# A fused macaron block on one core: squaring on GpSimd and adding the squares up on TensorE in the two ternary feed-forward stages

## The chip, the cores and the metric

One core of a Trainium2 chip runs the whole program. The time is the device time of one execution in microseconds, and lower is better. A core has five engines with queues of their own: TensorE (PE; its weight loads are shown as PEld), VectorE (DVE), ScalarE (ACT), GpSimd (POOL) and SyncE (SP). Each runs its instructions in the order of the program, and they meet only through semaphores.

## What is computed

The reference runs six sub-blocks on x of shape (2, 1024, 128), float32, that is 2048 tokens of width 128:

```python
x = x + 0.5 * _L0_ffn_ref(_layernorm(x), ...)     # mixture of experts
x = x + _L0_attn_ref(_layernorm(x), ...)          # windowed attention
x = x + 0.5 * _L0_ffn_ref(_layernorm(x), ...)
x = x + 0.5 * _L1_ffn_ref(_layernorm(x), ...)     # ternary feed-forward, "ter0"
x = x + _L1_attn_ref(_layernorm(x), ...)          # selective scan (Mamba)
x = x + 0.5 * _L1_ffn_ref(_layernorm(x), ...)     # ternary feed-forward, "ter1"
```

The change touches the ternary feed-forward alone. It is two linear layers with weights of -1, 0 and 1 with a gelu between them, and each layer divides its input by that input's root mean square over the features:

```python
rms = jnp.sqrt(jnp.sum(x * x, axis=-1, keepdims=True)) / jnp.sqrt(d)
x_norm = x / (rms + EPS)
h = gelu(_ternary_linear(x, w_up)); return _ternary_linear(h, w_down)
```

The second layer's division is made after its matmul: the kernel needs, for each token, the sum of the squares of its 512 hidden values h.

## The kernel before

The 2048 tokens are cut into four chunks of 512 (NC = 4, CH = 512); a chunk is four tiles of 128 tokens (TPC = 4). The hidden width of 512 is four blocks of 128 partitions (KB = 4), so hT, the hidden values transposed, is 128 partitions x 4 blocks x 512 tokens. hT, hsq (the squares) and ssum (their sum over the four blocks) are pieces of one large tile, and the profile calls all of them `rows`. The PSUM banks are called `bk`.

`Ffn` objects moe0, moe1, ter0 and ter1 share the functions below. For a ternary stage, a chunk c goes as follows.

- TensorE, `ffn_tensor`: `up(c)` is four matmuls of 128x128 weights by 512 tokens (L445), `token_sums(c - 1)` finishes the chunk before (L468: four matmuls, each with 128 columns of ssum as its weights and one column of ones moving, into psG), then the transposes of the next chunk's normalized input (L426), and `down(c)`, sixteen matmuls of 128x128 (L456) into psD. After the last chunk `token_sums(NC - 1)` stands alone, and the next stage's first projection (L841) is queued behind it.
- ScalarE, `ffn_scalar`: four gelus (L496, bank to hT), four squares (L502, hT to hsq), then the copy of the next transposed input to SBUF (L488).
- GpSimd, `ffn_pool`: blocks 0 and 1 added, blocks 2 and 3 added (L409), and the two results added into ssum (L413). Behind that in its queue stand the layer norm's `root` of a later chunk (L286, L289, L293) and `ffn_root(c)` (L417), a power of 0.5 on 128x4 values. `ffn_pool(c + 1)` is queued behind `ffn_root(c)`.
- VectorE, `ffn_vector`: layer norms of later chunks (`advance_two`: `second` is L267 to L279, `first` is L254 and L258), then `rms(c)` (L377 reads psG, then a wait for `ffn_root`, L379, L380), then `update(c)` (L388, four instructions that add the result to x).

So there is one loop of dependences from chunk to chunk: `token_sums(c)` on TensorE, L377 on VectorE, `ffn_root(c)` on GpSimd, and then `ffn_pool(c + 1)`, which stands behind it. The semaphores are f.h (gelu done), f.hsq (squares done), f.sq, f.ssum, f.ssq (token sums done), f.gsum (L377 done) and f.rms (L417 done). `ones` is a 128x128 tile of ones. Every float32 matmul is two records in the trace.

Of the kernel before, what the change touches and what calls it, by code (L numbers as in the profile page):

```python
# [7 lines left out]
ALU = mybir.AluOpType  # L8
ACT = mybir.ActivationFunctionType
AX = mybir.AxisListType  # L10

P = 128
# [8 lines left out]
def macaron_kernel(nc, x_in, w_qkvT, w_outT, b_out, Wg, w1, w2, in_wT, in_b, conv_w, conv_b,  # L21
# [8 lines left out]
    KB = DFF // P  # L30
# [13 lines left out]
    with ExitStack() as ctx:  # L44
        def sb(name, shape, dt=F32):
            return ctx.enter_context(nc.sbuf_tensor(name, shape, dt))
# [26 lines left out]
        identb = sb("identb", [P, P], BF16)  # L73
        ones = sb("ones", [P, P])
        qmask = sb("qmask", [P, HPG])
        sel = sb("sel", [KS3, NS, P], BF16)
        diagD = sb("diagD", [P, HV, P])
        minusb = sb("minusb", [4 * NS, 4 * NS], BF16)
# [325 lines left out]
                    ternary_weights(dve, c - 2)  # L404

        def ffn_pool(pool, f, c):
            for k in range(0, KB, 2):
                pool.wait_ge(f.hsq, c * KB + k + 2)
                nc.gpsimd.tensor_tensor(hsq[:, k, :], hsq[:, k, :], hsq[:, k + 1, :], ALU.add).then_inc(f.sq, 1)  # L409
            pool.wait_ge(f.sq, 2 * c + 2)  # L410
            if c > 0:
                pool.wait_ge(f.ssq, c)
            nc.gpsimd.tensor_tensor(ssum[:, :], hsq[:, 0, :], hsq[:, 2, :], ALU.add).then_inc(f.ssum, 1)  # L413

        def ffn_root(pool, f, c):
            pool.wait_ge(f.gsum, c + 1)
# [12 lines left out]
        def ffn_tensor(pe, f, following, psG_free, psD_free):  # L429
# [28 lines left out]
                                                skip_group_check=True)  # L458
                last.then_inc(f.down, 1)

            def token_sums(c):
                pe.wait_ge(f.ssum, c + 1)
                if c > 0:
                    pe.wait_ge(f.gsum, c)
                elif psG_free:
                    pe.wait_ge(*psG_free)
                for i in range(TPC):
                    last = nc.tensor.matmul(psG[:, i:i + 1], ssum[:, i * P:(i + 1) * P], ones[:, 0:1],  # L468
                                            start=True, stop=True)
                last.then_inc(f.ssq, 1)  # L470

            for c in range(NC):
                up(c)
                if f.ternary and c > 0:
                    token_sums(c - 1)
                if c + 1 < NC:
                    transposes(pe, f.ln, f.xT, c + 1)
                elif following:
                    following(pe)
                down(c)  # L480
            if f.ternary:
                token_sums(NC - 1)

# [6 lines left out]
        def ffn_scalar(act, f, following):  # L490
            if f.ternary:
                nc.scalar.preload_act_table(f.func)
            for c in range(NC):
                for k in range(KB):
                    act.wait_ge(f.up, c * KB + k + 1)
                    nc.scalar.activation(hT[:, k, :], bank[k][:, :], f.func).then_inc(f.h, 1)  # L496
                if f.ternary:
                    if c > 0:
                        act.wait_ge(f.ssum, c)
                    for k in range(KB):  # L500
                        act.wait_ge(f.h, c * KB + k + 1)
                        nc.scalar.activation(hsq[:, k, :], hT[:, k, :], ACT.Square).then_inc(f.hsq, 1)  # L502
                if c + 1 < NC:
                    copy_xT(act, f.ln, f.xT, c + 1, (f.up, (c + 1) * KB))
                elif following:
                    following(act)
                if not f.ternary:
                    act.wait_ge(f.topd, c + 1)
                    nc.scalar.activation(tope[:, :, :], topd[:, :, :], ACT.Exp).then_inc(f.tope, 1)

# [842 lines left out]
        def _(pool):  # L1353
# [36 lines left out]
            for c in range(2):  # L1390
                n_at.root(pool, c)
            attn_bias(pool, 0)
            link(nc.gpsimd.memset(xdbc[0][:, :], 1.0))
            link(nc.gpsimd.memset(minusb[:, :], 0.0))
            select(minusb[:, :], ALU.not_equal, -1.0, 0, [[-1, 4 * NS]], 1)
# [122 lines left out]
```

## Time and profile before

| | us |
|---|---|
| median of three runs | 594.12 (593.37 to 595.23) |
| the profiled execution | 593.37 |
| its span on the core | 591.6 |
| ter0, from the first L445 to the end of its last L468 | 237.57 to 276.05 |
| ter1, from the first L445 to the end of its last L468 | 550.26 to 586.06 |

| engine | busy | share of the span |
|---|---|---|
| PE | 493.6 | 83% |
| VectorE | 464.7 | 79% |
| GpSimd | 320.1 | 54% |
| ScalarE | 276.1 | 47% |

Times of an instruction are measured from the start of the span. The difference of 1.8 us between span and time lies around the program. In the timeline a row is a run of like instructions: start, length from the first start to the last end, engine, line, operation, output and inputs, count, and in brackets how long the engine sat idle before and who released it.

### The profile page before, as it was taken

To read this page: it belongs to the slowest core of one execution; us is meant where nothing else is said; L and a number is where in the kernel's file an instruction comes from. 1 tells how busy PE (TensorE), PEld (TensorE's weight loads), DVE (VectorE), ACT (ScalarE), POOL (GpSimd) and SP (SyncE) were. 2 spreads that over 40 slices of the span, in tenths; PEclk is the share of its full clock that TensorE was granted. 3 is DMA by queue.
4 is the path that set the end of the run, shared out by engine and by line. 5 is a ranking of instruction groups with operands and counts; after the bars stand their busy time and mean duration, and the time that the engine had idled before them with its cause. 6 is when DMAs were issued, how large, how long until landed. Compare 5 with 4: busy or idle time off the path is not lost.

```text
span 591.6 us, 10116 instructions
## 1 busy us (share of the span) xinstructions
PE 493.6 (83%) x3866; PEld 297.1 (50%) x3866; DVE 464.7 (79%) x902; ACT 276.1 (47%) x423; POOL 320.1 (54%) x232
## 2 busy tenths in 40 slices
PE   4997989999999999997894887686778768788995
PEld 2774677677777687665321232232223223235674
DVE  4579678587578457766977899999989998998752
ACT  1333665655555334644687472354235324330652
POOL 3147211203000102475104888999999999998573
PEclk9998999999889699998976799889879887999998
DMA  7000000000000000000056632344444333300011
GB/s 205 2 0 2 3 2 2 2 3 4 1 2 4 1 0 2 1 1 1 0 197 254 276 143 99 138 190 162 192 164 191 143 142 142 142 0 2 2 32 40
DMA packets 12322, 42.74 MB, mean 72 GB/s; under 512 B 2857, under 2 KB 8754, under 8 KB 10226
## 3 DMA queue, kind: packets, MB, share of 16 engines
q1 hardware_dynamic: 11458, 41.56, 18.4%
q8 instruction: 31, 0.51, 0.4%
q10 hardware_dynamic: 816, 0.53, 0.3%
q14 instruction: 17, 0.14, 0.1%
HBM read 40.78 MB, written 1.31 MB: 71 GB/s over the span
## 4 chain that ended last, share of the span: by engine, by line
PE 43%; DVE 17%; issue 17%; POOL 16%; ACT 7%; DMA 1%; POOLq 0%; DVEq 0%; ACTq 0%
POOL hC L1025 7%; PE bk L445 6%; PE bk L456 5%; PE bk L661 5%; PE bk L647 5%; DVE hst L947 5%; PE bk L1108 3%; PE bk L636 3%; POOL dBu L1008 3%; DVE xnT L279 2%; PE bk L624 2%; PE bk L1038 2%; ACT g L760 2%; POOL powers L293 2%; PE bk L616 2%
## 5 line engine op out<-in xcount | busy, mean ns | idle before, releaser
L1025 POOL TENSOR_TENSOR hC<-hst,rows 128x1024 f32<-128x1024 f32 x63 | 153.5, 2455 | 12.9 <-DVE hst L947 12.9
L1108 PE MATMUL bk<-hC,ident 128*128 128x512 f32 x256 | 135.3, 664 | 19.4 <-POOL hC L1025 13.5
L947 DVE TENSOR_TENSOR_SCAN hst<-bk,dBu 128x1024 f32<-128x1024 f32 x64 | 144.7, 2276 | 3.0 <-POOL dBu L1008 1.8
L1221 ACT ACTIVATE bk<-delta,aneg 128x1024 f32<-128x1024 f32 x64 | 71.5, 1118 | 114.8 <-DVE hst L947 114.2
L286 POOL TENSOR_TENSOR veps<-mv,lneps 128x4 f32<-128x4 f32 x24 | 5.0, 209 | 164.7 <-DVE mv L258 164.6
L1108 PEld LDWEIGHTS bk<-hC,ident 128*128 128x128 f32 x256 | 51.1, 208 | 80.3 <-issue 51.9
L496 ACT ACTIVATE rows<-bk 128x512 f32<-128x512 f32 x64 | 38.2, 597 | 71.5 <-PE bk L445 71.5
L534 DVE TENSOR_REDUCE smax<-bk 128x4 f32<-128x512 f32 x64 | 43.7, 683 | 27.4 <-PE bk L636 27.4
L927 DVE TENSOR_TENSOR dBu<-bk,du 128x1024 f32<-128x1024 f32 x48 | 57.8, 1204 | 8.4 <-PE bk L1088 8.3
L760 ACT COPY g<-bk 128x512 f32<-128x512 f32 x64 | 37.4, 584 | 49.5 <-PE bk L647 49.0
L1088 PE MATMUL bk<-s,sel 96*128 96x512 bf16 x96 | 31.8, 415 | 32.2 <-DVE dBu L927 29.3
L539 DVE TENSOR_TENSOR g<-bk,smax 128x512 f32<-128x512 f32 x64 | 44.3, 692 | 2.2
L647 PE MATMUL bk<-ident,g 128*128 128x128 f32 x256 | 43.4, 299 | 2.7 <-ACT g L754 2.7
L754 ACT ACTIVATE g<-g 128x512 f32<-128x512 f32 x64 | 40.8, 639 | 5.0 <-DVE g L539 4.2
L1088 PEld LDWEIGHTS bk<-s,sel 96*128 96x128 bf16 x96 | 8.2, 104 | 69.3 <-DVE dBu L927 49.6
L661 PE MATMUL bk<-rows,g 128*64 128x9 f32 x1024 | 38.2, 205 | 1.7
L1008 POOL TENSOR_TENSOR dBu<-rows,du 128x1024 f32<-128x1024 f32 x16 | 39.6, 2476 | 0.0
L661 PEld LDWEIGHTS bk<-rows,g 128*64 128x64 f32 x1024 | 33.9, 137 | 8.6 <-issue 5.6
L647 PEld LDWEIGHTS bk<-ident,g 128*128 128x128 f32 x256 | 32.1, 152 | 10.2 <-ACT g L754 6.0
L445 PE MATMUL bk<-xnT,wmoe 128*128 128x512 f32 x64 | 34.9, 695 | 0.0
L293 POOL TENSOR_TENSOR powers<-veps,lnpow 128x4 f32<-128x4 f32 (+1 forms) x24 | 29.5, 1229 | 1.9
L456 PE MATMUL bk<-wdn,rows 128*128 128x128 f32 x256 | 30.0, 275 | 0.0
(176 smaller groups left out, 795.0 us busy)
## 6 DMA issues: line engine op xcount, KB each, us to landing
rows<-c_rows SPq DMA_DIRECT2D x16, 2048.0 KB, 7.1
rows<-c_rows SPq DMA_DIRECT2D x4, 1024.0 KB, 9.5
x<-in_x_dram SPq DMA_DIRECT2D x4, 256.0 KB, 4.9
out_dram<-x SPq DMA_DIRECT2D x4, 256.0 KB, 2.3
wmoe<-in_w_dram ACTq DMA_DIRECT2D x2, 256.0 KB, 4.2
wup<-in_upT_dram SPq DMA_DIRECT2D x1, 256.0 KB
wdn<-in_downT_dram SPq DMA_DIRECT2D x1, 256.0 KB
wproj<-in_in_wT_dram SPq DMA_DIRECT2D x1, 256.0 KB
```

The costliest lines, as they stand in the source:

```text
L445: nc.tensor.matmul(bank[k][:, :], f.w_up[:, k * P:(k + 1) * P], xT[:, :], start=True, stop=True).then_inc(f.up, 1)
L456: last = nc.tensor.matmul(psD[c % 2][:, i * P:(i + 1) * P], hT[:, k, i * P:(i + 1) * P], f.w_down[:, k, :], start=(k == 0 and i == 0), sto ...
L539: nc.vector.tensor_tensor(ssub[:, j, :].rearrange("p (a k) -> p a k", a=HPG), s3d, m, ALU.subtract).then_inc(at["sub"], 1)
L647: last = nc.tensor.transpose(psPT[j % 2][:, a * P:(a + 1) * P], ssub[:, j, a * P:(a + 1) * P], ident[:, :])
L661: last = nc.tensor.matmul(psO[64 * s:64 * s + 64, h, :], pT[:, j, a * P + 64 * s:a * P + 64 * s + 64], va[:, t // TPC % 2, 2 * (t % TPC) + ...
L760: nc.scalar.copy(pT[:, j, :], psPT[j % 2]).then_inc(at["pts"], 1)
L927: nc.vector.tensor_tensor(dBu[k % 3][:, :], bk23[:, :], du[k // NS % 2][:, :], ALU.mult).then_inc(m2["dBu"], 1)
L947: nc.vector.tensor_tensor_scan(hst[k % 3][:, :], dA[k % 2][:, :], dBu[k % 3][:, :], 0.0, ALU.mult, ALU.add).then_inc(m2["scan"], 1)
L1008: nc.gpsimd.tensor_tensor(dBu[k % 3][:, :], brep[:, n // POOL_EVERY, :], du[k // NS % 2][:, :], ALU.mult).then_inc(m2["dBup"], 1)
L1025: nc.gpsimd.tensor_tensor(hC[k % 4][:, :], hst[k % 3][:, :], crep[:, k % 12, :], ALU.mult).then_inc(m2["hC"], 1)
L1108: last = nc.tensor.matmul(bk01[:, r * CH:(r + 1) * CH], ident[:, :], hC[k % 4][:, r * CH:(r + 1) * CH], start=(k % NS == 0), stop=(k % NS ...
L1221: nc.scalar.activation(dA[k % 2][:, :], delta[:, i, :], ACT.Exp, scale=aneg[:, h * NS + n:h * NS + n + 1]).then_inc(m2["dA"], 1)
```

## The change

In the two ternary stages the squares leave ScalarE and become four multiplications on GpSimd, hT by itself into hsq, one for each block. The three additions on GpSimd are gone. TensorE adds instead: `column_sums(c)`, after `down(c)`, multiplies each block of squares by 32 columns of ones, so that block k's sums over its 128 partitions stand in each of the 32 rows 32k to 32k+31 of psG. ScalarE copies psG to ssum. `token_sums` is as before except that the moving column is `quarter`, which is 1 in rows 0, 32, 64 and 96 and 0 elsewhere, so that it adds the four blocks. A block's multiplication waits for its gelu (f.h) and, from the second chunk on, for the column sums of the chunk before (f.sq); each column sum waits for its block's multiplication (f.hsq); the copy waits for f.sq. Five small memsets on GpSimd, in the attention stage, make `quarter`.

```diff
         def ffn_pool(pool, f, c):
-            for k in range(0, KB, 2):
-                pool.wait_ge(f.hsq, c * KB + k + 2)
-                nc.gpsimd.tensor_tensor(hsq[:, k, :], hsq[:, k, :], hsq[:, k + 1, :], ALU.add).then_inc(f.sq, 1)
-            pool.wait_ge(f.sq, 2 * c + 2)
-            if c > 0:
-                pool.wait_ge(f.ssq, c)
-            nc.gpsimd.tensor_tensor(ssum[:, :], hsq[:, 0, :], hsq[:, 2, :], ALU.add).then_inc(f.ssum, 1)
+            for k in range(KB):
+                pool.wait_ge(f.h, c * KB + k + 1)
+                if c > 0:
+                    pool.wait_ge(f.sq, c)
+                nc.gpsimd.tensor_tensor(hsq[:, k, :], hT[:, k, :], hT[:, k, :], ALU.mult).then_inc(f.hsq, 1)
...
-            def token_sums(c):
-                pe.wait_ge(f.ssum, c + 1)
+            def column_sums(c):
                 if c > 0:
                     pe.wait_ge(f.gsum, c)
                 elif psG_free:
                     pe.wait_ge(*psG_free)
+                for k in range(KB):
+                    pe.wait_ge(f.hsq, c * KB + k + 1)
+                    last = nc.tensor.matmul(psG[32 * k:32 * k + 32, :], ones[:, 0:32], hsq[:, k, :],
+                                            start=True, stop=True)
+                last.then_inc(f.sq, 1)
+
+            def token_sums(c):
+                pe.wait_ge(f.ssum, c + 1)
                 for i in range(TPC):
-                    last = nc.tensor.matmul(psG[:, i:i + 1], ssum[:, i * P:(i + 1) * P], ones[:, 0:1],
+                    last = nc.tensor.matmul(psG[:, i:i + 1], ssum[:, i * P:(i + 1) * P], quarter[:, 0:1],
                                             start=True, stop=True)
                 last.then_inc(f.ssq, 1)
...
                 down(c)
+                if f.ternary:
+                    column_sums(c)
...
-                if f.ternary:
-                    if c > 0:
-                        act.wait_ge(f.ssum, c)
-                    for k in range(KB):
-                        act.wait_ge(f.h, c * KB + k + 1)
-                        nc.scalar.activation(hsq[:, k, :], hT[:, k, :], ACT.Square).then_inc(f.hsq, 1)
                 if c + 1 < NC:
                     copy_xT(act, f.ln, f.xT, c + 1, (f.up, (c + 1) * KB))
                 elif following:
                     following(act)
-                if not f.ternary:
+                if f.ternary:
+                    act.wait_ge(f.sq, c + 1)
+                    if c > 0:
+                        act.wait_ge(f.ssq, c)
+                    nc.scalar.copy(ssum[:, :], psG).then_inc(f.ssum, 1)
+                else:
...
+            link(nc.gpsimd.memset(quarter[:, :], 0.0))
+            for k in range(KB):
+                link(nc.gpsimd.memset(quarter[32 * k:32 * k + 1, :], 1.0))
```

GpSimd, chunks 0 and 1 of ter0, from the memset of the scan's buffer (`wmoe`) on. Before:

```order
L1414 MEMSET wmoe 128x1024
L409 TENSOR_TENSOR rows<-rows 128x512 x2
L413 TENSOR_TENSOR rows<-rows 128x512
L286 TENSOR_TENSOR veps<-mv,lneps 128x4
L289 TENSOR_TENSOR veps<-mv,zeros 128x4
L293 TENSOR_TENSOR powers<-veps,lnpow 128x8
L417 TENSOR_TENSOR gz<-gz,half 128x4
L409 TENSOR_TENSOR rows<-rows 128x512 x2
L413 TENSOR_TENSOR rows<-rows 128x512
```

and now (all later lines of the file are shifted):

```order
L1424 MEMSET wmoe 128x1024
L412 TENSOR_TENSOR rows<-rows 128x512 x4
L287 TENSOR_TENSOR veps<-mv,lneps 128x4
L290 TENSOR_TENSOR veps<-mv,zeros 128x4
L294 TENSOR_TENSOR powers<-veps,lnpow 128x8
L416 TENSOR_TENSOR gz<-gz,half 128x4
L412 TENSOR_TENSOR rows<-rows 128x512 x4
```

Three instructions of 128x512 between one `ffn_root` and the next `root` became four; nothing else in this queue has another place.

TensorE, chunks 0 and 1 of ter0 (bk67 holds psG and one of the two psD banks). Before:

```order
L456 MATMUL bk67<-wdn,rows 128x128 x16
L445 MATMUL bk01<-xnT,wup 128x512 x2
L445 MATMUL bk2345<-xnT,wup 128x512 x2
L468 MATMUL bk67<-ones,rows 128x1 x4
L426 MATMUL bk2345<-ident,xnT 128x128 x4
L456 MATMUL bk2345<-wdn,rows 128x128 x16
L445 MATMUL bk01<-xnT,wup 128x512 x2
```

and now:

```order
L455 MATMUL bk67<-wdn,rows 128x128 x16
L467 MATMUL bk67<-rows,ones 32x512 x4
L444 MATMUL bk01<-xnT,wup 128x512 x2
L444 MATMUL bk2345<-xnT,wup 128x512 x2
L474 MATMUL bk67<-quarter,rows 128x1 x4
L425 MATMUL bk2345<-ident,xnT 128x128 x4
L455 MATMUL bk2345<-wdn,rows 128x128 x16
L467 MATMUL bk67<-rows,ones 32x512 x4
L444 MATMUL bk01<-xnT,wup 128x512 x2
```

The four column sums stand between a chunk's `down` and the next chunk's `up`, so `up` is now queued behind whatever they wait for.

## Rows read from the trace of the kernel before

**Rows 1.** Busy table of the page, whole span.
```profile
PE 493.6 (83%) x3866; PEld 297.1 (50%) x3866; DVE 464.7 (79%) x902; ACT 276.1 (47%) x423; POOL 320.1 (54%) x232
```

**Rows 2.** Windows of ter0 and ter1: busy of each engine, granted clock.
```profile
core 0: us, PE busy (x) PEld busy (x) DVE busy (x) ACT busy (x) POOL busy (x), PEclk, DMA share, GB/s
245.00:254.70 9.70, 9.38 (x56) 6.69 (x55) 6.44 (x18) 4.94 (x9) 7.61 (x9) 1.00 0.00 0
263.30:271.90 8.60, 8.57 (x55) 6.36 (x53) 6.15 (x21) 6.22 (x10) 6.25 (x7) 1.00 0.01 3
271.90:276.00 4.10, 1.00 (x9) 1.00 (x10) 4.03 (x12) 0.00 (x0) 2.97 (x3) 1.00 0.00 0
276.00:281.30 5.30, 5.30 (x11) 2.21 (x11) 2.54 (x16) 1.37 (x2) 2.20 (x3) 0.68 0.00 0
```

**Rows 3.** Timeline of ter1: TensorE's chunk 1, undisturbed by waits.
```profile
557.81 3.60 PE L445 MATMUL bk<-xnT,wup 128*128 128x512 f32 x8
561.24 0.95 PE L468 MATMUL bk<-ones,rows 128*128 128x1 f32 x8
562.52 3.74 PE L456 MATMUL bk<-wdn,rows 128*128 128x128 f32 x32
566.10 3.60 PE L445 MATMUL bk<-xnT,wup 128*128 128x512 f32 x8
```

**Rows 4.** Timeline of ter1's last chunk: the loop through all engines.
```profile
578.90 0.95 PE L468 MATMUL bk<-ones,rows 128*128 128x1 f32 x8
...
579.88 0.16 DVE L377 TENSOR_SCALAR gz<-bk 128x4 f32<-128x4 f32 x1 [4.73 <-PE bk L468]
580.13 1.02 POOL L417 TENSOR_TENSOR gz<-gz,half 128x4 f32<-128x4 f32 x1 [3.81 <-DVE gz L377]
581.12 2.50 POOL L409 TENSOR_TENSOR rows<-rows 128x512 f32<-128x512 f32 x2
581.18 1.24 DVE L379 TENSOR_SCALAR gz<-gz 128x4 f32<-128x4 f32 x1 [1.13 <-POOL gz L417]
...
583.70 1.26 POOL L413 TENSOR_TENSOR rows<-rows 128x512 f32<-128x512 f32 x1
585.01 0.97 PEld L468 LDWEIGHTS bk<-ones,rows 128*128 128x128 f32 x8 [1.67 <-POOL rows L413]
```

**Rows 5.** Timelines of the first chunks: ter0's, then ter1's.
```profile
244.14 0.95 POOL L1414 MEMSET wmoe<- 128x1024 f32 x1
245.01 3.60 PE L445 MATMUL bk<-xnT,wup 128*128 128x512 f32 x8
245.05 2.49 POOL L409 TENSOR_TENSOR rows<-rows 128x512 f32<-128x512 f32 x2
...
556.51 2.50 POOL L409 TENSOR_TENSOR rows<-rows 128x512 f32<-128x512 f32 x2
```

**Rows 6.** Lines by source: ns min/median/max, first and last start, forms.
```profile
L409 POOL TENSOR_TENSOR rows<-rows x16: 1261/1268/1272, 245.0 to 582.3; 128x512 f32<-128x512 f32 x16
L525 POOL TENSOR_TENSOR rows<-rows,qmask x12: 1038/1039/1043, 71.8 to 146.3; 128x512 f32<-128x512 f32 x12
L1414 POOL MEMSET wmoe<- x1: 952/952/952, 244.1 to 244.1; 128x1024 f32 x1
L488 ACT COPY xnT<-bk x20: 571/580/586, 9.2 to 572.3; 128x512 f32<-128x512 f32 x20
L445 PE MATMUL bk<-xnT,wup x64: 592/592/697, 237.6 to 578.5; 128*128 128x512 f32 x64
```

**Rows 7.** Timeline of the end of ter0 and the stage behind it.
```profile
275.00 1.05 PE L468 MATMUL bk<-ones,rows 128*128 128x1 f32 x8 [3.13 <-POOL rows L413]
...
275.92 5.38 PE L841 MATMUL bk<-xnT,wproj 128*128 128x512 f32 x8
...
279.86 1.13 DVE L388 SCALAR_TENSOR_TENSOR x<-bk,gs,x 128x128 f32<-128x128 f32 x4
...
281.84 1.12 DVE L279 TENSOR_SCALAR xnT<-x,mv,powers 128x128 f32<-128x128 f32 x4 [0.85 <-PE bk L426]
```

**Rows 8.** Timeline of attention: 32x64 tiles of TensorE.
```profile
62.23 1.21 PE L636 MATMUL bk<-delta,rows 32*64 32x128 f32 x64
```

**Rows 9.** Timeline of GpSimd in attention, around the place of the new memsets.
```profile
47.54 0.14 POOL L1394 MEMSET minusb<- 64x64 bf16 x1
...
54.63 2.00 POOL L1399 TENSOR_SCALAR_AFFINE_SELECT sel<-sel 96x2048 bf16<-96x2048 bf16 x1
61.89 1.27 POOL L519 TENSOR_TENSOR x<-x,bo 128x512 f32<-128x512 f32 x1 [5.26 <-DVE xnT L279]
```

More of the change, by code:

```diff
@@ L75, in macaron_kernel @@
         qmask = sb("qmask", [P, HPG])
+        quarter = sb("quarter", [P, 1])
         sel = sb("sel", [KS3, NS, P], BF16)
```

## Prediction, made blind

> **What bounds the kernel now.** I read the busy table first, for what has room. TensorE works 83% of the span, GpSimd 54%, ScalarE 47% [rows 1]. By that alone, moving squares from ScalarE to GpSimd looks neutral. The change lives in two stretches of some 37 us, though, so I read those by windows: in a chunk of ter0 TensorE is busy 9.38 of 9.70 us and 8.57 of 8.60, GpSimd 7.61 and 6.25, ScalarE only 4.94 and 6.22 [rows 2]. The two engines that get work are the two that are nearly full, and the one that is relieved has air. Then the timelines, for what a chunk waits for. A chunk of TensorE with nothing late takes 8.29 us, from one L445 at 557.81 to the next at 566.10 [rows 3]. Beside it runs a loop through GpSimd. From L468 it is 0.98 us to L377 (578.90 to 579.88), 0.25 to L417, 0.99 to the first addition, 3.84 until the sum is there (581.12 to 584.96), and L468 starts 0.05 later [rows 4]. In the last chunk and at both stage ends TensorE waits for that: 3.13 us before the last L468 of ter0, 1.67 before that of ter1 [rows 4, 7].
>
> **ScalarE.** Four squares of a chunk go, a copy of psG comes, which I take at L488's 0.58 us [rows 6]. The copy of the next input moves ahead, but it was not waited for in these chunks. Worth nothing.
>
> **GpSimd.** Three instructions become four multiplications of 128x512. No row shows a multiplication of two full operands in this shape. Bounds: L409, an addition of two full operands, takes 1.268 us; L525, a multiplication by a broadcast column, 1.039; a memset of 128x1024 takes 0.952, or 0.48 for half of it, and reads nothing [rows 6]. I take L409's. Two of them fill 2.50 us [rows 4], so starts are 1.23 apart and four last 4.92. They cannot begin early: `ffn_pool(c + 1)` is queued behind `ffn_root(c)`, and that waits through L377 for the token sums of c, which TensorE does after `up(c + 1)`. In the kernel before that order already held, but only the sum depended on it. Now `column_sums(c + 1)` and with it the next `up` stand behind it.
>
> **The new loop.** Let T be the start of `up(c + 1)`. L468 starts at T + 3.44 (557.81 to 561.24) [rows 3]; L377, L417 and the first multiplication follow after 0.98, 0.25 and 0.99 [rows 4], that is at T + 5.66. The last is done at T + 10.58, and its column sum starts at T + 10.63. A column sum streams 512 columns twice like L445, whose four matmuls take 3.44 us, 0.86 each, and whose record lasts 0.592 [rows 3, 6]. To its last result that is 0.43 + 0.59 = 1.02; the next `up` can start 0.86 to 1.02 after it. I take 0.95. So T' = T + 11.6 against 8.29 to 9.7 before.
>
> TensorE itself must fit: 8.29 plus four column sums. If they run one behind the other that is 8.29 + 3.44 = 11.73; if the four narrow tiles run side by side it is 9.15. That tiles of this array do overlap is seen in attention, where 64 records of 128 columns take 1.21 us [rows 8], while at the pace of L456, 32 such records in 3.74 [rows 3], they would take 7.5. Either way the loop through GpSimd and TensorE's own work are within 0.15 us of one another, and 11.6 stands.
>
 The trace does not show such a gap around L636, so I leave it to the range.
>
> **ter0.** The first multiplications start where L409 did, at 245.05, behind the memset of `wmoe` [rows 5]. They end at 249.97, some 0.1 later since VectorE's instructions come between; the column sum follows, and `up(1)` starts at 251.1 where it started at 245.01. That first 6.1 us is bare waiting, as `down(0)` is done and only GpSimd works. Three periods give 285.9. Then the copy: 0.75 us with its two hand-overs, and the last token sums start at 286.6, 11.6 later than 275.00 [rows 7].
>
> Part of it comes back behind. Before, TensorE had been idle for 3.13 us when it reached L841. In 276.0 to 281.3 the granted clock averaged 0.68, a stretch at the lower level of 1.2 GHz, and the eight records of L841 took 5.38 us against 3.60 for L445 of the same shape [rows 2, 3, 7]. Now TensorE has column sums until 0.7 us before the last token sums. I expect the clock at 2.4 GHz and L841 1.8 us quicker. Its end would then be late by 9.9. VectorE's line has to keep up: its last update waits for `root` of the next stage and `ffn_root(3)` on GpSimd, both behind the last multiplications, and comes out at 289.65 against 279.86, which is 9.8. The L279 at 281.84 [rows 7] follows both, so **ter0 costs 9.9**. The scan between the stages is only shifted.
>
> **ter1.** The first multiplication starts at 556.51 [rows 5]. Four of them, 0.1 and a column sum give `up(1)` at 562.5 instead of 557.81. Three periods and the copy bring the last token sums to 598.0 against 585.01 [rows 4]: **ter1 costs 13.0**. What follows to the end is unchanged.
>
> **Small parts.** Five memsets for `quarter`, each by L1394's 0.14 [rows 9] with its hand-over, are about 1 us on GpSimd. They are covered by the 5.26 us that it idles before L519 at 61.89 [rows 9]; without that cover they would cost that 1 us. GpSimd's longer stretch also holds up VectorE: L379 lasts 1.24 us beside L409 [rows 4], and each such instruction ends where one of GpSimd's does. One more multiplication costs VectorE up to 1.2 us a chunk. It is done with its layer norms some 3 us before the next L377 falls due, so this is covered except at the end of ter0, where it is in the 9.8.
>
> **Sum.** 9.9 + 13.0 = 22.9. On the profiled execution's 593.37 (span 591.6) that gives **616.3**, and the median of the runs is 0.75 above that execution.
>
> **Rivals.**
> - *The square is cheaper.* At L525's 1.039, four take 4.04: 0.88 less in each of eight chunks, 7.0 in all, if the column sums overlap at least in part. That gives **609.3**. For it: L525 is the one multiplication of this shape. Against: its second operand is one value a partition. Chance 0.13.
> - *The square reads one operand.* Both operands are the same tile. Halfway between memset and L525, at 0.76, the loop is 9.7, and TensorE at about 10.4 with half an overlap decides: 1.9 + 3 x 1.2 = 5.5 less a stage, **605.3**. The Trainium skill's GPSIMD Engine Reference, section Elementwise — side-by-side cycle accounting, has two-input instructions bound by the shared read port at about 2.6 cycles an element and a one-input loop of 512 elements at 769 ns; if the square ran like the latter it would be this case, and L409's 1268 ns speaks for the former. Chance 0.05.
> - *TensorE becomes the bound.* Column sums in series with a stall of 0.2 at each change of shape: 12.1 a period, six times 0.5 more, **619.3**. Chance 0.09.
> - *The clock falls.* Waiting for squares at the lower level would cost 1.8 us a time, as L841 did: without the gain behind ter0 **618.1**, with two more **621.7**. Against it: TensorE is never idle over 1.3 us in a period. Chance 0.04.
> - *Not slower.* GpSimd falls off the path, and the stages run at TensorE's pace with all four column sums at once. At 0.48 a square, `up(1)` comes 3.0 earlier than in my sum and each period is 2.45 shorter: 10.3 a stage, **595.7**. Below 0.40 a square it would be within 0.3% of before. That needs both the price of an instruction that reads nothing and full overlap. Chance 0.02.
> - *Forecast* as summed, 0.67.
>
> **How the numbers follow.** The likeliest case gives 616.3. The range takes in L525's price at one end and series, stalls and a lost clock at the other: 608.5 to 622. A measurement can tell about 0.3% (1.8 us) from no change. Faster by more: 0.01. Within: 0.02. Slower: 0.97.
>
> **What would show it.** In the profile after: the multiplication at 1.2 to 1.3 us, in runs of four of about 4.9; `up` starting 11.6 us apart; TensorE's idle time before the column sums released by GpSimd, some 5 us in the first chunk of each stage; ter0's last token sums at 286.6; the first projection behind it at a granted clock near 1.00. I would be wrong if the multiplication is not priced like the addition, or if `up` did not wait for it.

## The result, and the profile after

The changed kernel takes a median of 610.0 us (608.25 to 613.21, four runs) against 594.67 us (593.37 to 598.55, four runs) for the kernel before on the same chip: a ratio of **1.029, interval 1.024 to 1.034**. It is slower, by 15.3 us between the medians and by 17 us if the ratio is laid on 594.67. The forecast was 616.3, its range 608.5 to 622; the rival with a cheaper square had said 609.3. The profiled execution of the changed kernel took 616.64, near the top of what this kernel was seen to do (608.25 to 618.64 over 23 executions), so its stages have to be compared one by one and not by their total.

The busy table of the changed kernel, which answers to [rows 1]:

```profile
PE 518.7 (84%) x3930; PEld 304.1 (49%) x3930; DVE 463.4 (75%) x902; ACT 265.1 (43%) x399; POOL 321.9 (52%) x245
```

ScalarE is busy 11 us less (276.1 to 265.1), TensorE 25.1 more, GpSimd 1.8 more. TensorE carries 64 more records, two for each of 32 column sums. The windows, one for each chunk of ter0 and one for the stage behind it, answer to [rows 2]:

```profile
core 0: us, PE busy (x) PEld busy (x) DVE busy (x) ACT busy (x) POOL busy (x), PEclk, DMA share, GB/s
242.20:254.70 12.50, 11.45 (x54) 5.99 (x52) 9.82 (x35) 2.86 (x5) 6.87 (x8) 1.00 0.01 1
254.70:265.50 10.80, 10.80 (x61) 6.87 (x60) 5.48 (x21) 3.56 (x6) 6.99 (x8) 1.00 0.00 0
265.50:276.30 10.80, 10.80 (x61) 6.87 (x60) 6.87 (x26) 3.56 (x6) 6.21 (x7) 1.00 0.01 2
276.30:287.90 11.60, 10.93 (x62) 6.89 (x61) 6.64 (x27) 4.20 (x8) 6.22 (x7) 1.00 0.00 0
287.90:293.60 5.70, 5.02 (x21) 2.82 (x21) 2.26 (x11) 3.26 (x5) 2.18 (x3) 1.00 0.00 0
```

Here lies a trap. TensorE is "busy" 10.80 of 10.80 us, as if it were the bound. The timeline of one such chunk shows that it is not (all engines; a bracket is idle time and what ended it):

```profile
256.54 1.88 PE L444 MATMUL bk<-xnT,wup 128*128 128x512 f32 x4
...
258.26 0.95 PE L474 MATMUL bk<-quarter,rows 128*128 128x1 f32 x8
...
259.25 0.16 DVE L378 TENSOR_SCALAR gz<-bk 128x4 f32<-128x4 f32 x1 [3.96 <-PE bk L474]
...
259.49 1.01 POOL L416 TENSOR_TENSOR gz<-gz,half 128x4 f32<-128x4 f32 x1 [2.06 <-DVE gz L378]
259.54 3.74 PE L455 MATMUL bk<-wdn,rows 128*128 128x128 f32 x32
...
260.46 4.03 POOL L412 TENSOR_TENSOR rows<-rows 128x512 f32<-128x512 f32 x4
...
263.21 2.39 PE L467 MATMUL bk<-rows,ones 128*32 128x512 f32 x8
...
263.55 0.14 PEld L467 LDWEIGHTS bk<-rows,ones 128*32 128x32 f32 x2 [0.20 <-POOL rows L412]
...
264.55 0.14 PEld L467 LDWEIGHTS bk<-rows,ones 128*32 128x32 f32 x2 [0.86 <-POOL rows L412]
...
265.52 0.30 PEld L444 LDWEIGHTS bk<-xnT,wup 128*128 128x128 f32 x2 [0.84 <-issue]
265.52 1.55 PE L444 MATMUL bk<-xnT,wup 128*128 128x512 f32 x3
```

The group L467 starts at 263.21, right after `down`, and is counted busy for 2.39 us. Its weight loads tell the truth: the last pair waits 0.86 for L412, which is done at 260.46 + 4.03 = 264.49, and is loaded at 264.55. The next `up` starts 0.97 later. The groups fill the gaps between them with modelled ends, so a busy share of 100% can hide a wait for GpSimd, as it does here. This is the forecast's loop: from `up` (254.72) it is 3.54 us to L474, 0.99 to L378, 0.24 to L416, 0.97 to L412, 4.03 for four squares, 0.06 and 0.97 to the next `up` at 265.52. Together 10.80.

In the first chunk of ter0 the same group spans three such waits and one that shows as idle:

```profile
250.85 3.94 PE L467 MATMUL bk<-rows,ones 128*32 128x512 f32 x8 [1.05 <-POOL rows L412]
```

The square itself, and the end of ter0, which answers to [rows 7] (lines by source, then TensorE's timeline):

```profile
L412 POOL TENSOR_TENSOR rows<-rows x32: 1039/1041/1044, 249.7 to 605.5; 128x512 f32<-128x512 f32 x32
```

```profile
287.88 1.05 PE L474 MATMUL bk<-quarter,rows 128*128 128x1 f32 x8 [0.68 <-ACT rows L513]
288.79 3.68 PE L848 MATMUL bk<-xnT,wproj 128*128 128x512 f32 x8
292.31 0.60 PE L425 MATMUL bk<-ident,xnT 128*128 128x128 f32 x4
293.59 0.70 PE L848 MATMUL bk<-xnT,wproj 128*128 128x512 f32 x1 [0.68 <-ACT xnT L496]
```

The square takes 1.041 us, not 1.268. L848, the line that was L841, takes 3.68 us at a granted clock of 1.00 where it took 5.38 at 0.68 [rows 2, 7].

The whole ledger of the two profiled spans, 591.6 and 614.9, in us. "Stage" is from a stage's first `up` to the start of its last token sums.

```
                                  before    after    difference
start to ter0's first up          237.6     242.2      +4.6
ter0 stage                         37.43     45.69     +8.3
last token sums of ter0 to the
  second group of L841/L848         7.40      5.71     -1.7
from there to ter1's first up     267.86    269.63     +1.8
ter1 stage                         34.75     45.07    +10.3
last token sums of ter1 to end      6.6       6.6       0.0
sum                                                   +23.3
```

The 4.6 us ahead of ter0 are taken as scatter and not as the change's. In the profiled executions of the experiments below, that same stretch lasts 234.5 to 241.5 us, and 238.9 in a second profiled execution of the changed kernel. Without it 18.7 us are left, which lies within the interval of the ratio (14.5 to 20.0 us on 594.67).

The 18.6 us of the two stages have two parts of about the same size. The first chunks, from `up(0)` to `up(1)`, take 12.54 and 11.92 us against 7.45 and 7.55 before: 9.5 us. Nothing of `ffn_root` stands ahead of these squares. They wait in GpSimd's queue behind `root` and, in ter0, the memset of `wmoe`, as the first additions did before, but now `up(1)` waits for them. The other 9.1 us lie in the later chunks, where the loop through `ffn_root` sets the pace.

### The profile page after: what moved, and what is told of

Its sections match the earlier page's. It is cut to its first block, busy times and chain, and to the rows that moved or that the text cites. A ratio compares the mean times of both kernels' runs of the same rounds, so it can differ in the third digit from the quotient of the medians.

```text
span 614.9 us, 10251 instructions
## 1 busy us (share of the span) xinstructions
PE 518.7 (84%) x3930; PEld 304.1 (49%) x3930; DVE 463.4 (75%) x902; ACT 265.1 (43%) x399; POOL 321.9 (52%) x245
## 4 chain that ended last, share of the span: by engine, by line
PE 46%; issue 19%; POOL 15%; DVE 12%; ACT 6%; DMA 1%; POOLq 0%; ACTq 0%; DVEq 0%
PE bk L444 7%; POOL hC L1032 7%; PE bk L455 6%; PE bk L668 5%; PE bk L654 4%; DVE hst L954 4%; PE bk L1115 3%; PE bk L643 3%; POOL dBu L1015 3%; PE bk L631 2%; POOL rows L412 2%; PE bk L467 2%; PE bk L1045 2%; ACT g L767 2%; PE bk L623 2%
## 5 line engine op out<-in xcount | busy, mean ns | idle before, releaser
L654 PE MATMUL bk<-ident,g 128*128 128x128 f32 x256 | 45.5, 309 | 3.2 <-ACT g L761 3.2
L654 PEld LDWEIGHTS bk<-ident,g 128*128 128x128 f32 x256 | 34.0, 158 | 11.0 <-ACT g L761 6.6
L412 POOL TENSOR_TENSOR rows<-rows 128x512 f32<-128x512 f32 x32 | 32.3, 1041 | 0.0
```

Of the source, the lines that this page charges most:

```text
L412: nc.gpsimd.tensor_tensor(hsq[:, k, :], hT[:, k, :], hT[:, k, :], ALU.mult).then_inc(f.hsq, 1)
L654: last = nc.tensor.transpose(psPT[j % 2][:, a * P:(a + 1) * P], ssub[:, j, a * P:(a + 1) * P], ident[:, :])
```

## Experiments

All durations in this section are from the profiled execution of each kernel; ratios are to the kernel before, run beside it. Line numbers are those of each kernel's own file.

**The changed kernel again.** No edit.

> The changed kernel once more, unaltered. Its profiled execution spent 4.6 us more than the one of before ahead of the ternary stages, where no instruction differs but five small memsets, and VectorE's last multiplication of the scan lasted 5.66 us against 3.35. Theory: both are scatter of the executions, so that the part ahead of ter0's first up (237.57 us before, 242.19 after) and that instruction differ again here, while the stages repeat: 45.7 us from ter0's first up to its last token sums, 45.1 in ter1, within 0.2. Rival: they belong to the change, and 242 and 5.66 come again. The ratio to before repeats 1.029 within 0.005.

Measured: median 610.78 us, ratio 1.024 (1.018 to 1.031). `up` to `up` 12.54, 10.81, 10.81 in ter0 and 11.93, 10.81, 10.80 in ter1; stages 45.71 and 45.09. The stages repeat within 0.02 us, while the stretch ahead of them moved by 3.3. So that half of the expectation held. The other half did not: VectorE's last multiplication of the scan took 5.65 us again, where scatter would have moved it; the section on the prediction comes back to it. What a stage takes is thus a far sharper measure than the run's time, and the other experiments are read by it first.

**What sets the price of the square.** Of a chunk's four instructions one is left as it is; one adds the same tile to itself, one multiplies `hT` by `wup`, one adds `wup`. The sums of squares are therefore not the reference's.

```diff
-                nc.gpsimd.tensor_tensor(hsq[:, k, :], hT[:, k, :], hT[:, k, :], ALU.mult).then_inc(f.hsq, 1)
+                if k == 0:
+                    nc.gpsimd.tensor_tensor(hsq[:, k, :], hT[:, k, :], hT[:, k, :], ALU.mult).then_inc(f.hsq, 1)
+                elif k == 1:
+                    nc.gpsimd.tensor_tensor(hsq[:, k, :], hT[:, k, :], hT[:, k, :], ALU.add).then_inc(f.hsq, 1)
+                elif k == 2:
+                    nc.gpsimd.tensor_tensor(hsq[:, k, :], hT[:, k, :], wup[:, :], ALU.mult).then_inc(f.hsq, 1)
+                else:
+                    nc.gpsimd.tensor_tensor(hsq[:, k, :], hT[:, k, :], wup[:, :], ALU.add).then_inc(f.hsq, 1)
```

> GpSimd's four instructions of a chunk become four forms of the same size: the block times itself (as in the changed kernel), the block plus itself, the block times a second tile of the same shape (wup), the block plus that tile. The output is therefore not the reference's: the sums of squares are wrong, nothing else. The changed kernel's multiplication took 1.041 us where the removed addition (two tiles, written in place) took 1.268. Theory 1, the operands: two reads of one tile are cheaper, so the two forms on one tile take 1.04 and the two on different tiles 1.24 to 1.27. Theory 2, the operation: both multiplications 1.04, both additions 1.27. Theory 3, writing in place: all four 1.04. The stages should be longer than the changed kernel's by 0.4 us a chunk by theory 1, by 0.2 to 0.4 by theory 2, by 0 by theory 3.

GpSimd's groups in ter0 (busy us, mean ns):

```profile
L417 POOL TENSOR_TENSOR rows<-rows,wup 128x512 f32<-128x512 f32 x4 | 5.1, 1266 | 0.0
L419 POOL TENSOR_TENSOR rows<-rows,wup 128x512 f32<-128x512 f32 x4 | 5.1, 1265 | 0.0
L413 POOL TENSOR_TENSOR rows<-rows 128x512 f32<-128x512 f32 x4 | 4.2, 1040 | 0.0
L415 POOL TENSOR_TENSOR rows<-rows 128x512 f32<-128x512 f32 x4 | 4.2, 1038 | 0.0
```

The operation does not matter: multiplication and addition cost the same, 1.040 and 1.038 on one tile, 1.266 and 1.265 on two. What matters is whether both operands are the same tile. Nor does writing in place: L409 wrote over its input and took 1.268, these do not. The four instructions, two of them dearer, also lengthen the period, from 10.80 to 11.26: 0.46 for two times 0.226. The price of a square goes one for one into the distance of two `up`s.

**Squares ahead of `ffn_root`.** GpSimd gets chunk c + 1's squares before it waits for chunk c's token sums.

```diff
+            ffn_pool(pool, ter0, 0)
             for c in range(NC):
-                ffn_pool(pool, ter0, c)
+                if c + 1 < NC:
+                    ffn_pool(pool, ter0, c + 1)
...
+            ffn_pool(pool, ter1, 0)
             for c in range(NC):
-                ffn_pool(pool, ter1, c)
+                if c + 1 < NC:
+                    ffn_pool(pool, ter1, c + 1)
```

> The changed kernel with GpSimd's queue in another order: the squares of chunk c + 1 stand ahead of ffn_root(c), so they no longer wait for the token sums of chunk c. Same instructions, same count. Theory 1: the period of 10.80 us from one up to the next is the loop token sums, L378, ffn_root, four squares, last column sum. Then up to up falls to 9.5 to 9.8 us (TensorE's own 8.29 and four column sums side by side), each stage is shorter by about 3 x 1.1 us, and the whole kernel by 6 to 7 us (about 1.018 of before). Rival: TensorE's own work sets it (8.3 + 2.3 us of column sums), and the period stays between 10.5 and 10.8, the kernel within 1 us of the changed one. The first chunk of each stage, which has nothing ahead to skip, keeps its 12.5 and 11.9 us by both.

Measured: median 608.8, ratio 1.021 (1.011 to 1.031). `up` to `up` 12.54, **9.48**, 11.17 and 11.36, **9.48**, 12.79. So where nothing else is late the loop is gone and a chunk falls from 10.80 to 9.48 us: the order of GpSimd's queue, not its load, had set the period, as the forecast said. The expectation of 6 to 7 us less for the kernel did not come true: the two stages gain 3.8 us together, and the ratios of the two kernels, 1.021 and 1.024 beside the same runs, cannot be told apart. In the chunk after it a new wait shows (timelines in ter0, then in ter1):

```profile
262.27 4.21 DVE L280 TENSOR_SCALAR xnT<-x,mv,nscale 128x128 f32<-128x128 f32 x4
...
262.37 4.03 POOL L412 TENSOR_TENSOR rows<-rows 128x512 f32<-128x512 f32 x4 [2.45 <-ACT rows L504]
...
266.54 0.66 PE L425 MATMUL bk<-ident,xnT 128*128 128x128 f32 x4 [1.52 <-DVE xnT L280]
...
585.79 0.74 PE L425 MATMUL bk<-ident,xnT 128*128 128x128 f32 x4 [1.52 <-DVE xnT L280]
586.33 5.32 PE L455 MATMUL bk<-wdn,rows 128*128 128x128 f32 x32
```

The squares now run beside VectorE's layer norm. Its four L280, 1.12 us when GpSimd is quiet ([rows 7], L279), take 4.21, and end one by one with GpSimd's instructions. TensorE's transposes wait 1.52 us for them. In ter1 the granted clock is then 0.68 from 586.3 to 591.6, and L455 takes 5.32 us instead of 3.74. The 3.8 us are 43.44 + 43.50 against 45.69 + 45.07. The second and the last chunk of each stage gain 1.3 to 1.7 us; the third gives back 0.4 in ter0 and 2.0 in ter1. Ter1's first chunk, expected to stay at 11.92, gains 0.56, for a reason that lies at the end of the scan (below).

**The first squares early.** Here only chunk 0's squares move, ahead of `n_ter0.root(pool, 2)`, and in ter1 alike.

```diff
                 n_ter0.root(pool, c)
+            ffn_pool(pool, ter0, 0)
             n_ter0.root(pool, 2)
...
-            for c in range(3):
+            for c in range(2):
                 n_ter1.root(pool, c)
+            ffn_pool(pool, ter1, 0)
+            n_ter1.root(pool, 2)
```

> The changed kernel with only the first chunk's four squares of each stage moved in GpSimd's queue, ahead of the layer norm root of chunk 2 (and in ter0 of the memset of wmoe). Theory: up(1) comes 12.5 us after up(0) in ter0 and 11.9 in ter1 only because GpSimd reaches those squares after root and memset; moved, up(1) comes at 8.6 to 9.2 after up(0), 3.3 to 3.9 us earlier in ter0 and 2.7 to 3.3 in ter1, and the kernel is 6 to 7 us shorter than the changed one (about 1.018 of before). Rival: root of chunk 2, now late, holds back VectorE's layer norm and the transposes of chunk 2, and up(2) gives back 2 us or more of it. The later periods stay at 10.80.

Measured: 614.1 to 615.0 in three executions (a fourth took 2609.35 us, for a reason that no trace here shows, and is not in the ratio), ratio 1.030 (1.024 to 1.037), so no gain over the change. `up` to `up` in the first chunk 11.32 in ter0 and 13.15 in ter1, where the change has 12.54 and 11.92; the later ones are unchanged at 10.80. My own expectation fell. TensorE's timeline of ter1's first chunk:

```profile
559.40 3.70 PE L444 MATMUL bk<-xnT,wup 128*128 128x512 f32 x8 [0.68 <-ACT xnT L496]
565.76 0.66 PE L425 MATMUL bk<-ident,xnT 128*128 128x128 f32 x4 [2.66 <-DVE xnT L280]
566.26 5.37 PE L455 MATMUL bk<-wdn,rows 128*128 128x128 f32 x32
571.55 1.06 PE L467 MATMUL bk<-rows,ones 128*32 128x512 f32 x8
```

The column sums come without a wait, but everything ahead of them is late: 2.66 us for the layer norm that the squares hold back, and then L455 at the lower clock (window 566.2 to 571.6: 0.68). The transposes waited as long in ter0 (2.56), and there L455 took its usual 3.74 at a clock of 1.00. That is 1.6 of the 1.8 us between the two stages. The 5 us at the front of each stage are no slot that one can simply fill: VectorE and GpSimd want the same time.

**Squares back on ScalarE, column sums kept.** The change without its GpSimd part.

```diff
-            for k in range(KB):
-                pool.wait_ge(f.h, c * KB + k + 1)
-                if c > 0:
-                    pool.wait_ge(f.sq, c)
-                nc.gpsimd.tensor_tensor(hsq[:, k, :], hT[:, k, :], hT[:, k, :], ALU.mult).then_inc(f.hsq, 1)
...
+                if f.ternary:
+                    if c > 0:
+                        act.wait_ge(f.sq, c)
+                    for k in range(KB):
+                        act.wait_ge(f.h, c * KB + k + 1)
+                        nc.scalar.activation(hsq[:, k, :], hT[:, k, :], ACT.Square).then_inc(f.hsq, 1)
```

> One part of the change alone: the column sums on TensorE, the copy and quarter stay, but the squares go back to ScalarE (four of 0.62 us a chunk) and GpSimd has neither squares nor additions. Theory 1, GpSimd is what the changed kernel waits for: the period falls from 10.80 to TensorE's own work, 8.29 plus four column sums side by side, which took 1.0 us in the kernel with the squares moved ahead, so 9.3 to 9.5; up(1) comes 8.4 to 8.6 after up(0); from the first up to the last token sums a stage takes 36.5 to 37.5 us, about before's 37.4 in ter0 and 2 to 3 over its 34.75 in ter1; the kernel 1.000 to 1.007 of before. Rival, the column sums themselves are the cost (2.3 us a chunk on TensorE): the period stays at 10.6 and a stage above 40.

Measured: median 596.76 over ten runs, ratio **0.999 (0.995 to 1.003)**. `up` to `up` 8.54, 9.48, 9.48 and 8.71, 9.48, 9.48; stages 37.75 and 37.53 against 37.43 and 34.75 before. TensorE's timeline:

```profile
247.83 3.74 PE L448 MATMUL bk<-wdn,rows 128*128 128x128 f32 x32
251.50 1.06 PE L460 MATMUL bk<-rows,ones 128*32 128x512 f32 x8
252.50 3.70 PE L437 MATMUL bk<-xnT,wup 128*128 128x512 f32 x8
256.03 0.95 PE L467 MATMUL bk<-quarter,rows 128*128 128x1 f32 x8
```

Four column sums take 1.00 us, from 251.50 to the next `up` at 252.50: they run side by side. The links around them are hardly longer: `down` to the column sums is 3.67 us where `down` lasted 3.57 before (562.52 to 566.10, 3.58, [rows 3]), and `up` to L467 3.53 where it was 3.43 [rows 3]. So the column sums are affordable, though not free: the two stages are 3.1 us longer than before. The ratio does not show these 3 us (its interval ends at 1.8), and why is open. What cost the time of the change was the squares in GpSimd's queue, in a stage's first chunk behind `root` and the memset, in the later ones behind `ffn_root`.

**One tile instead of four.** All column sums go into rows 0 to 31, accumulating, so that they can't run side by side; the token sums read 32 rows.

```diff
-                    last = nc.tensor.matmul(psG[32 * k:32 * k + 32, :], ones[:, 0:32], hsq[:, k, :],
-                                            start=True, stop=True)
+                    last = nc.tensor.matmul(psG[0:32, :], ones[:, 0:32], hsq[:, k, :],
+                                            start=(k == 0), stop=(k == KB - 1))
...
-                nc.scalar.copy(ssum[:, :], psG).then_inc(f.ssum, 1)
+                nc.scalar.copy(ssum[0:32, :], psG[0:32, :]).then_inc(f.ssum, 1)
```

> The changed kernel with all four column sums accumulated in the same 32 columns of the array and the same 32 rows of psG (the copy and the token sums read those 32 rows; the result is the same sum). Nothing else moves. Theory 1: in the changed kernel the narrow tiles run side by side, and the first three are done when the last square is. In one tile they must follow one another at 0.86 us each, so that the last starts 2.57 us after down ends instead of when its square is there: the period grows from 10.80 to 11.9 or 12.0, and a stage by about 3.5 us to 49. Rival: they do not overlap in the changed kernel either, and the period stays at 10.8. The first chunk keeps 12.5, as its squares come 1.0 us apart, further than one column sum lasts.

Measured: 618.4 us in one run; `up` to `up` 12.53, 12.32, 12.32 and 11.91, 12.32, 12.32. TensorE's timeline of chunk 1:

```profile
253.15 1.05 PE L474 MATMUL bk<-quarter,rows 32*128 32x1 f32 x8
254.12 0.66 PE L425 MATMUL bk<-ident,xnT 128*128 128x128 f32 x4
254.62 3.74 PE L455 MATMUL bk<-wdn,rows 128*128 128x128 f32 x32
258.28 3.62 PE L467 MATMUL bk<-rows,ones 128*32 128x512 f32 x8
261.83 0.70 PE L444 MATMUL bk<-xnT,wup 128*128 128x512 f32 x1
```

One behind the other they take 3.55 us (258.28 to 261.83), and TensorE's own work is the bound, 0.3 to 0.4 above what I expected: the token sums have yet another shape here, and 0.97 us pass from it to the transposes (253.15 to 254.12), where 0.81 did before (561.24 to 562.05). The first chunk, in which TensorE waits for squares, is as before. So at this price of the square the overlap of the four tiles is worth 1.5 us a chunk, while the forecast had called it indifferent.

**Both halves done otherwise.** The squares stay on ScalarE but are written in bf16, and the token sums take them directly as weights, 16 matmuls of one column each. Column sums, the copy of psG and GpSimd's part all go.

```diff
-        hsq = home(2048, KB, CH)
+        hsq = home(2048, KB * CH // 2).bitcast(BF16).rearrange("p (k n) -> p k n", k=KB)
...
+                pe.wait_ge(f.hsq, c * KB + KB)
                 for i in range(TPC):
-                    last = nc.tensor.matmul(psG[:, i:i + 1], ssum[:, i * P:(i + 1) * P], quarter[:, 0:1],
-                                            start=True, stop=True)
+                    for k in range(KB):
+                        last = nc.tensor.matmul(psG[:, i:i + 1], hsq[:, k, i * P:(i + 1) * P], onesb[:, 0:1],
+                                                start=(k == 0), stop=(k == KB - 1))
...
                 if f.ternary:
-                    column_sums(c)
+                    token_sums(c)
```

> The squares on ScalarE, written as bfloat16, and the token sums straight from them: sixteen matmuls (128 columns of a block of squares as weights, one column of ones moving, accumulated over the four blocks), behind down(c). No additions on GpSimd, no column sums, no ssum, no copy, no float32 token sums. Theory: with GpSimd off the loop a stage runs at TensorE's pace, 8.29 less 0.81 for the old token sums plus sixteen loads of bfloat16 weights at 0.06 to 0.10 us each, that is a period of 8.4 to 9.0, up(1) at 8.4 to 9.0 after up(0), and the last token sums at 33 to 34.5 us from the first up: 3 to 4 us less than before in ter0, 0.5 to 1.5 in ter1. With the wait for GpSimd at both stage ends gone the kernel comes to 0.988 to 0.996 of before. Rival: before, the waits for GpSimd were covered by VectorE's layer norms anyway, and the kernel stays within 0.3% of before.

Measured: median **581.64 us**, ratio **0.975 (0.970 to 0.979)**, faster than the kernel before, and so than the change, and by more than expected, in the periods (8.4 to 9.0 expected) as in the stages (33 to 34.5). `up` to `up` 7.85, 7.93, 7.93 and 7.95, 7.93, 7.93; stages 31.24 and 30.90 against 37.43 and 34.75 before. TensorE's timeline of a chunk, then the windows of two:

```profile
245.26 0.54 PE L461 MATMUL bk<-onesb,rows 128*128 128x1 bf16 x16
245.67 3.68 PE L437 MATMUL bk<-xnT,wup 128*128 128x512 f32 x8
249.18 0.60 PE L418 MATMUL bk<-ident,xnT 128*128 128x128 f32 x4
249.62 3.74 PE L448 MATMUL bk<-wdn,rows 128*128 128x128 f32 x32
253.19 0.54 PE L461 MATMUL bk<-onesb,rows 128*128 128x1 bf16 x16
```

```profile
237.80:245.70 7.90, 7.90 (x63) 5.92 (x61) 5.22 (x27) 4.94 (x9) 2.88 (x4) 1.00 0.01 2
245.70:253.60 7.90, 7.90 (x66) 5.92 (x62) 4.55 (x26) 4.94 (x9) 2.96 (x4) 1.00 0.00 0
```

Sixteen token sums take 0.41 us of TensorE (245.26 to 245.67), half of the 0.81 that four in f32 took before. Here the busy share does mean the bound: 3.51, 0.44, 3.57 and 0.41 us follow on each other, 7.93 in all, with no wait in a weight load. GpSimd has no big instruction left in a chunk, and TensorE paces the stage alone.

## Why the prediction held, and where it was off

**The bound and its direction: right.** `up` did wait for the squares, the squares for `ffn_root`'s wait in GpSimd's queue, and that for the token sums behind `up`. Three runs support it from three sides: dearer squares lengthen the period by just their price (10.80 to 11.26), another order in GpSimd's queue takes it to 9.48 where nothing else is late, and without GpSimd it is 9.48 or less throughout and the kernel's time not to be told from before. For the first chunks the mechanism is read from the trace, and e1's dearer squares lengthen them as well (12.54 to 12.98); the run that moved these squares only traded the wait for another.

**The step that failed: the price of the square.** The section on GpSimd took L409's 1.268 us, an addition of two tiles; the square took 1.041. By the forecast's own sign ("I would be wrong if the multiplication is not priced like the addition") this step was wrong, although a multiplication of two tiles is priced like an addition. The rival "the square is cheaper" had the right number (L525's 1.039), for another reason than the true one: not that it multiplies, but that both its operands are one tile. The kernel before could have told that the operation plays no part: GpSimd multiplies two tiles in the scan there, at twice the length and 2.35 us, which is what an addition of this length takes (L981 at its quickest, 2.343):

```profile
L1025 POOL TENSOR_TENSOR hC<-hst,rows x63: 2330/2348/3355, 321.4 to 537.5; 128x1024 f32<-128x1024 f32 x63
```

The 1.039 of L525, which names one full tile and one column, fits the operands as well.

Four squares last 4.03 instead of 4.92, 7.1 us over eight chunks. The Trainium skill's GPSIMD Engine Reference, section Elementwise — side-by-side cycle accounting, puts two-input instructions at the floor of a read port that the inputs share, and the best case of a tight loop over 512 elements at 769 ns. The trace lies between: a square names two inputs and costs 1.041, neither 0.769 nor the 1.266 of two tiles.

**The period: 10.80 instead of 11.6.** Squares -0.89; `up` to the token sums 3.54 instead of 3.44, +0.10; the other links within 0.03. The rival's price gives 10.7 and misses only that tenth.

**The stages.** ter0 cost 8.3 us up to its last token sums instead of 11.6, ter1 10.3 instead of 13.0. Their four chunks came to 12.54 + 10.80 + 10.80 + 11.55 against a forecast of 13.5 + 11.6 + 11.6 + 12.3, and 11.92 + 10.80 + 10.81 + 11.55 against 12.2 + 11.6 + 11.6 + 12.3. In ter1's first chunk 0.6 of the 0.9 that the cheaper squares save was lost again: the first square starts 6.85 us after `up(0)`, where L409 started 6.25 after it, for the reason given below with the end of the scan. The wait in a stage's first chunk was there as described, some 5 us: from the end of `down` to `up(1)` it is 4.9 us in ter0 and 4.1 in ter1, of which the profile shows 1.05 and 0.27 as idle time before the first column sum; the rest lies between the column sums, counted as busy.

**"Either way within 0.15 us": wrong.** The forecast held it indifferent whether the four column sums run side by side. Its own two figures for TensorE's work were 11.73 and 9.15 beside a loop of 11.6, so the 0.15 held for the first alone. They do run side by side: 1.00 us for four against 3.55 in one tile. Had they not, the period would have been 12.3, more than 11.6. At the price taken for the square the two bounds nearly met; at the true one they are 1.5 apart. Two terms that agree by chance make a forecast look firmer than it is.

**The change of tile shape: 0.1 us at most.** Two links are a tenth longer than before: 3.67 for 3.57 from `down` to what follows, 3.54 for 3.44 from `up` to the token sums. The second is no price of the shape, though. Ter1's first `up` is as long in the kernel before, where no shape changes around it; it takes 3.60 only where it follows `down` without a break [rows 3]:

```profile
550.26 3.70 PE L445 MATMUL bk<-xnT,wup 128*128 128x512 f32 x8 [0.68 <-ACT xnT L488]
```

The Trainium skill, TensorEngine Tiling (Array Packing), section Tiling Modes, has a changed mode drain the array. What the runs leave for it is the tenth behind `down`, once a chunk, against some 0.2 for each of two changes in the forecast's rival; whether even that tenth is the shape's was not tried.

**The clock behind ter0: right, and then lost again.** L848 was 1.7 us quicker, 1.8 was expected, and the loss at that point is 8.3 - 1.7 = 6.6, against 9.9. The scan was to be "only shifted". At its end, though, the 1.7 went away: from the start of VectorE's last multiplication to ter1's first `up` it is 12.64 us before and 14.36 after. The timelines of GpSimd and VectorE there, first before:

```profile
537.62 3.35 DVE L960 TENSOR_TENSOR hC<-hst,rows 128x1024 f32<-128x1024 f32 x1
...
539.85 3.34 POOL L981 TENSOR_TENSOR x<-x,bop 128x1024 f32<-128x1024 f32 x1
```

and after:

```profile
546.47 4.66 POOL L1032 TENSOR_TENSOR hC<-hst,rows 128x1024 f32<-128x1024 f32 x2
...
548.86 5.66 DVE L967 TENSOR_TENSOR hC<-hst,rows 128x1024 f32<-128x1024 f32 x1
...
551.10 2.33 POOL L988 TENSOR_TENSOR x<-x,bop 128x1024 f32<-128x1024 f32 x1
```

VectorE's last multiplication is recorded from 537.62 and 548.86 on, when GpSimd is in its own last hC, and seems to wait for that to end, at 539.89 and 551.13. Then GpSimd's addition of `bop` stands ready too. Before, VectorE went first: it ended at 540.97 and GpSimd's instruction stretched to 3.34. After, GpSimd went first, took its 2.33, and VectorE ended at 554.52, 1.09 us behind it. This is 2.3 us for VectorE. The Trainium skill's page SBUF — State Buffer, section SBUF: two separate sides, describes the port that the two share as an exclusive lock for a whole instruction, taken by whichever starts first. The trace agrees on the turns: each of the two comes out one instruction late when it is second. It does not bear out that the earlier start decides: in both kernels VectorE's record starts over 2.2 us ahead of the addition's, and in the kernel after GpSimd went first. VectorE's instruction lasted 3.34 or 3.35 in the kernel before, with the squares ahead of `ffn_root` and in the bf16 version, and 5.64 to 5.66 in both profiled executions of the change and in all others, among them the one without any square on GpSimd. From its start to ter1's first `up` it is 12.6 us in the first three kernels' executions and 14.3 or 14.4 in the other six, and GpSimd's first instruction of 128x512 in ter1, in the kernels that have one in this place, starts 6.25 or 6.29 us after `up(0)` in the former and 6.85 to 6.87 in the latter. It is thus no effect of the squares as such. What decides who comes first was not tried, and stays open; as the kernel before was profiled once, it is not shown either that these 1.8 us belong to the change.

**Small parts.** ScalarE and the five memsets cost nothing that shows. That VectorE's delay beside GpSimd is covered held for the changed order; it does not hold for other orders, as the two runs that moved squares showed.

**The sum.** The terms that the forecast had are +8.3 - 1.7 + 10.3 = 16.9 in place of 22.9, of which the square accounts for 7.1, with some 1.1 back from the tenths in the later chunks and the first chunk of ter1. With the 1.8 us of the scan's end it is 18.7, the ledger's rest. The median of 610.0 lies in the range because the range reached down to the rival's price; it is nearer to the rival's 609.3 than to 616.3. That the profiled execution took 616.64 is luck: 4.6 us of it are the scatter ahead of ter0.

## What to carry to other kernels

Follow who waits for whom in each engine's queue before weighing busy shares: an instruction that is moved inherits every wait ahead of it, and here a queue busy 52% of the span made the kernel 2.9% slower. Work moved to GpSimd needs a look at what VectorE does at the same time: beside the squares its layer norm took 4.21 us instead of 1.12. And ask whether the moved work is needed at all: a sum over partitions that tolerates bf16 went straight through TensorE as 16 matmuls in 0.41 us, and that version, in which GpSimd has no squares either, is 2.5% faster than before.

## What the runs showed of the hardware that was not expected

- An instruction of GpSimd that names one tile twice is cheaper than one on two tiles: 1.04 against 1.27 us for 128x512 f32, addition or multiplication alike.
- VectorE's L280 and GpSimd's squares alternate, one for one: four that take 1.12 us together otherwise take 4.21 beside four squares, and 3.27 where three of them fall beside squares.
- A wait of TensorE may or may not cost the clock. After 2.56 us (ter0) and 2.66 us (ter1) of waiting in the same place, the granted clock was 1.00 in one and 0.68 in the other; after 1.52 us likewise 1.00 and 0.68. So the length of the wait alone does not decide it, and what does was not tried.
- Four matmuls on 32-column tiles with 512 f32 columns each cost 1.00 us in four tiles and 3.55 one behind the other in one.
- A bf16 matmul with full weights and one moving column costs 0.41 / 16 = 26 ns in a row of sixteen.
